# Graph layers of a GNN kernel: one add per slot for GCN, a later register load and interleaved statistics for SAGE

## Chip, cores and metric

The kernel runs on one core of a Trainium2 chip. The metric is the device time of one execution in microseconds, from the first to the last instruction and what lies around them. Three executions of the kernel before took 8181.11, 8188.31 and 8188.47 us; the median is 8188.31 us.

## What is computed

A graph of 50000 nodes and 25000 edges with 128 features per node passes through pre-norm residual blocks. Two of them concern this change. The first has three SAGE layers, the second three GCN layers:

```python
# SAGE, three times (inv_deg = 1 / max(deg, 1))
agg = segment_sum(h[src], dst, num_segments=N) * inv_deg
h = leaky_relu(agg @ Wl.T + b + h @ Wr.T, 0.01)
# GCN, three times (norm = dinv[src] * dinv[dst], every node has a loop to itself)
h = x @ W
out = segment_sum(h[src] * norm[:, None], dst, num_segments=n) + b
h = relu(out)            # the first layer adds the residual x @ Wr + br
```

After each block comes `x = x + h`, and the next block starts from the layer norm of x with a ReLU. An MLP block, an attention block and a last block follow; the change does not touch them.

## The kernel before

Every layer multiplies before it aggregates. A layer leaves two tables in DRAM: T, from which neighbours are gathered, and S, the node's own share. The next layer sets each node's aggregate to its row of S and adds the gathered rows of T. Nodes are cut into NB = 98 blocks of 512, of which each holds SUB = 4 tiles of 128 nodes. Edges, sorted by target, are cut into NC = 196 chunks of 128. A plan made on the chip lists NT = 588 steps, each a pair of one chunk and one tile, and takes SUB = 4 steps as a slot: 147 slots. `conv_layer` runs once for each of six layers, named here sage0 to sage2 and gcn0 to gcn2. In it each engine has a list of stages with a lag in slots, and `sweep` writes them out in order of the slot; an engine works strictly through its own list, and semaphores tie the engines together.

- GpSimd (POOL) gathers a chunk of T with an indirect DMA (L1297) into a ring of 16.
- SyncE (SP) issues every other transfer, each of 256 KB: the one-hot matrices of a slot (`load_hot`, L1317), the block of S (`prefill`, in `load_rows`, L1128) into a ring AG of RB = 56 blocks, and the stores (`store_rows`, L1132). Where a layer ends a block (sage2, gcn2: `ends`) it also loads and stores x; sage2 stores the transposed activation GT, gcn0 loads it (L1333), gcn2 stores HA.
- TensorE (PE): `work` reads the slot's four places in the gather ring and then the count of chunks it needs from the table `tabs` into registers, waits for the adds of two slots ago, runs three filler matmuls in the fill and throughout sage2 (L1391), and multiplies the four one-hot matrices with the gathered rows (L1399). `turn` transposes a finished block (L1412), `project` multiplies GT with the residual weight in gcn0 (L1419), `multiply` applies the next layer's weight (L1226 for two outputs of SAGE, L1431 for one).
- VectorE (DVE): `add` reads four addresses into registers and adds four tiles of 128x128 from PSUM into AG, each scaled by WS (L1466) and each after a wait for the one before it, as two steps may hit one tile. In ending layers `leak_row`, `join` (L1497), `stats` (L1504, L1510) and `invert` follow; `add_res` in gcn0, `take_bias` in sage1 and gcn1 (L1535).
- ScalarE (ACT): `evacuate`, `take` (L1616 for To, L1627 for So), and in ending layers `root` and `apply` (L1599). To, So and Hn are rings of two.

The first finished block is complete after OPEN = 51 slots. Up to there a layer only fills (here "the fill"); from there each slot also finishes a block ("the open part"). Loads of S end at slot 98 of 147, which halves the open part: in its first half S is still loaded, in its second not. Two waits matter below:

```python
it.wait_ring(act, st, 2)      # take: the store of To from two blocks ago has landed
it.wait(pe, added, SUB, -SUB) # work: the adds of the slot before the last are done
```

## Time and profile before

| | us |
|---|---|
| median of three runs | 8188.31 |
| range of the three | 8181.11 to 8188.47 |
| profiled execution | 8168.03 |
| span of its instructions | 8166.3 |
| sage2: slots 0 to 50, 50 to 98, 98 to 146 | 116.6, 294.8, 298.6 |
| gcn0, the same | 117.4, 213.7, 213.8 |
| gcn1, the same | 119.1, 204.8, 167.9 |
| gcn2, the same | 116.7, 228.4, 234.0 |

The stretches are cut at the first adds of slots 0, 50, 98 and 146 of a layer; divided by 50 or 48 they give the time of one slot. The six layers lie between 1763 and 5221 us of the span. In the view of stretches the columns are the stretch, its length, the busy time of each engine with its number of instructions, the granted TensorE clock as a share of full speed, the share of time that the 16 DMA engines were busy, and the rate. Matmuls overlap, so their busy time is more than what the array does.

### The profile page before, as it was taken

To read this page: it belongs to the slowest core of one execution; us is meant where nothing else is said; L and a number is where in the kernel's file an instruction comes from. 1 tells how busy PE (TensorE), PEld (TensorE's weight loads), DVE (VectorE), ACT (ScalarE), POOL (GpSimd) and SP (SyncE) were. 2 spreads that over 40 slices of the span, in tenths; PEclk is the share of its full clock that TensorE was granted. 3 is DMA by queue.
4 is the path that set the end of the run, shared out by engine and by line. 5 is a ranking of instruction groups with operands and counts; after the bars stand their busy time and mean duration, and the time that the engine had idled before them with its cause. 6 is when DMAs were issued, how large, how long until landed. Compare 5 with 4: busy or idle time off the path is not lost. (4 is left out here: it accounts for less than half of the span.)

```text
span 8166.3 us, 156189 instructions
## 1 busy us (share of the span) xinstructions
PE 6020.0 (74%) x31021; PEld 4238.6 (52%) x31118; DVE 5142.1 (63%) x17972; ACT 3086.1 (38%) x7991; POOL 3575.4 (44%) x3847
## 2 busy tenths in 40 slices
PE   6769977687979766667766744599999962334998
PEld 1334423566857645545656543488887632223554
DVE  7968779787757666644456667444444335555998
ACT  1522215442513157725614334323232420002887
POOL 1633316354343322142243332245454027776999
PEclk9989969899999988889999965699999975555999
DMA  5033310488788788778777787566665972222554
GB/s 207 1 130 122 119 74 1 167 295 265 264 269 280 240 290 287 256 246 292 247 254 249 249 284 250 189 193 188 192 188 170 328 263 59 60 59 81 164 166 136
DMA packets 885583, 1587.16 MB, mean 194 GB/s; under 512 B 128087, under 2 KB 234482, under 8 KB 884104
## 3 DMA queue, kind: packets, MB, share of 16 engines
q1 hardware_dynamic: 608358, 1158.24, 42.0%
q0 software_dynamic: 109888, 241.89, 11.2%
q10 hardware_dynamic: 167010, 182.94, 6.3%
q8 instruction: 172, 2.82, 0.2%
q14 instruction: 155, 1.27, 0.1%
HBM read 890.73 MB, written 694.61 MB: 194 GB/s over the span
## 5 line engine op out<-in xcount | busy, mean ns | idle before, releaser
L1297 POOL DMA_INDIRECT gcn_G<-T,by_dstother x588 | 559.7, 952 | 1180.6 <-PE gcn_psS L1399 757.9
L1297 POOL DMA_INDIRECT sage_G<-T,by_dstother x588 | 579.1, 985 | 1074.0 <-PE sage_psS L1399 757.0
L1466 DVE SCALAR_TENSOR_TENSOR gcn_AG<-gcn_psS,WS_dinv,gcn_AG 128x128 f32 x1764 | 618.3, 350 | 467.3 <-DVE gcn_AG L1466 248.2
L1466 DVE SCALAR_TENSOR_TENSOR sage_AG<-sage_psS,WS_inv,sage_AG 128x128 f32 x1764 | 617.9, 350 | 462.9 <-DVE sage_AG L1466 220.4
L1399 PE MATMUL gcn_psS<-gcn_G,gcn_OH 128*128 x3528 | 593.1, 321 | 379.2 <-DVE gcn_AG L1466 339.8
L1399 PEld LDWEIGHTS gcn_psS<-gcn_G,gcn_OH 128*128 128x128 f32 x3528 | 529.2, 225 | 464.8 <-issue 443.4
L881 PE MATMUL e_psS<-e_msg,e_same 128*128 128x136 f32 x392 | 156.3, 502 | 585.9 <-issue 430.8
L1755 ACT ACTIVATE mlp_HT<-mlp_psH,m_b 128x512 f32<-128x512 f32 x392 | 269.4, 687 | 772.5 <-PE mlp_psH L1704 772.5
L1399 PEld LDWEIGHTS sage_psS<-sage_G,sage_OH 128*128 128x128 f32 x3528 | 462.7, 196 | 128.5 <-issue 96.9
L1399 PE MATMUL sage_psS<-sage_G,sage_OH 128*128 x3528 | 489.6, 283 | 32.3 <-POOLq L1290 19.4
L1704 PEld LDWEIGHTS mlp_psH<-ident,mlp_R 128*128 128x128 f32 x3136 | 412.8, 192 | 188.3 <-issue 188.3
L1679 POOL DMA_INDIRECT mlp_R<-PRE,ridx x392 | 421.1, 1074 | 192.7 <-issue 110.0
L1737 DVE TENSOR_TENSOR mlp_X<-mlp_psO,mlp_X 128x512 f32<-128x512 f32 x98 | 67.7, 691 | 601.6 <-PE mlp_psO L1715 601.6
L881 PEld LDWEIGHTS e_psS<-e_msg,e_same 128*128 128x128 f32 x392 | 98.2, 311 | 644.3 <-issue 635.9
L1704 PE MATMUL mlp_psH<-ident,mlp_R 128*128 128x128 f32 x3136 | 414.1, 275 | 0.0
L1226 PE MATMUL sage_psO<-s_w,sage_hT 128*128 128x256 f32 x1568 | 380.9, 386 | 41.4 <-ACT sage_So L1623 24.9
L1701 PE MATMUL mlp_psH<-mlp_hT,m_w 128*128 128x512 f32 x784 | 403.0, 596 | 3.9 <-DMA mlp_R<-PRE,ridx 3.9
L778 POOL DMA_INDIRECT e_G<-KV,by_dstother x196 | 192.9, 984 | 413.6 <-SPq L769 348.7
L1715 PE MATMUL mlp_psO<-m_w,mlp_HT 128*128 128x128 f32 x3136 | 366.0, 275 | 0.0
L1616 ACT ACTIVATE gcn_To<-gcn_psO,dinv 128x128 f32<-128x128 f32 x784 | 223.8, 370 | 374.0 <-DMA T<-gcn_To 131.3
L1715 PEld LDWEIGHTS mlp_psO<-m_w,mlp_HT 128*128 128x128 f32 x3136 | 358.0, 192 | 0.0
L922 POOL DMA_INDIRECT pre_G<-in_edge_attr_dram,by_srcother x196 | 202.0, 1031 | 328.7 <-PE pre_psT L989 279.1
(375 smaller groups left out, 15351.8 us busy)
## 6 DMA issues: line engine op xcount, KB each, us to landing
gcn_OH<-OH SPq DMA_DIRECT2D x441, 256.0 KB
sage_AG<-S SPq DMA_DIRECT2D x294, 256.0 KB
T<-sage_To SPq DMA_DIRECT2D x294, 256.0 KB
S<-sage_So SPq DMA_DIRECT2D x294, 256.0 KB
sage_OH<-OH SPq DMA_DIRECT2D x294, 256.0 KB
gcn_AG<-S SPq DMA_DIRECT2D x294, 256.0 KB
PRE<-pre_rows SPq DMA_DIRECT2D x49, 1024.0 KB
T<-gcn_To SPq DMA_DIRECT2D x196, 256.0 KB
```

What stands on the lines that cost most here:

```text
L881: ins = nc.tensor.matmul(psS[s][0:EC, 0:W], same[:, s, :], values, start=True, stop=first)
L922: pool.indirect_dma_start(out=G[g % 2][:, m, :], out_offset=None, in_=table, in_offset=bass.IndirectOffsetOnAxis(ap=t["other"][:, c:c + 1] ...
L1226: last = nc.tensor.matmul(psO[2 * s + m // 2][:, m % 2 * 2 * D:(m % 2 + 1) * 2 * D], hT[:, s, m * P:(m + 1) * P], w, start=True, stop=True)
L1297: pool.indirect_dma_start(out=G[:, c % RG * D:(c % RG + 1) * D], out_offset=None, in_=T_in[:, :], in_offset=bass.IndirectOffsetOnAxis(ap=b ...
L1399: last = nc.tensor.matmul(psS[s][:, m * P:(m + 1) * P], OH[:, it.mod(4), m * P:(m + 1) * P], G[:, bass.ds(at[m], D)], start=True, stop=True)
L1466: nc.vector.scalar_tensor_tensor(here, psS[s][:, m * P:(m + 1) * P], WS[:, bass.ds(it.lin(SUB, m), 1)], here, ALU.mult, ALU.add)\
L1616: last = nc.scalar.activation(To[:, s, m, :], psO[s][:, m * P:(m + 1) * P], ACT.Copy, scale=k["dinv"][:, bass.ds(it.lin(SUB, m), 1)])
L1679: pool.indirect_dma_start(out=R[:, s % RL, m, :], out_offset=None, in_=pre, in_offset=bass.IndirectOffsetOnAxis(ap=k["ridx"][:, c:c + 1], ...
L1701: nc.tensor.matmul(psH[g][:, :], k["m_w1"][:, 0, g * P:(g + 1) * P], hT[:, u % 2, :], start=True, stop=True)
L1704: last = nc.tensor.matmul(psH[g][:, m * P:(m + 1) * P], R[:, u % RL, m, g * P:(g + 1) * P], k["ident"][:, :], start=False, stop=True, skip ...
L1715: last = nc.tensor.matmul(psO[s][:, m * P:(m + 1) * P], HT[:, s, g, m * P:(m + 1) * P], k["m_w2"][:, g, :], start=g == 0, stop=g == HG - 1)
L1755: nc.scalar.activation(HT[:, u % 2, g, :], psH[g][:, :], ACT.Relu, bias=k["m_b1"][:, g:g + 1]).then_inc(relud1, 1)
```

## The change

`conv_layer` now serves the SAGE layers alone. There `work` loads the count of gathered chunks after the wait and the fillers, not before them. In sage2 `add` and the statistics of a block alternate: an add of a tile, then the `bn_stats` of a tile, four times, and both now stand behind `leak_row` and `join`. sage2 no longer writes S: neither the four activations into So nor the store.

The GCN layers go through the new `conv_slots`. T holds rows scaled by dinv of their node; AG starts from T itself (from S in gcn2, where S = T + bias * root) and sums plain rows. `work` reads eight registers with one load: the places in the gather ring and the offsets of the four steps' tiles from the slot's first. It zeroes the PSUM bank with a matmul of zeros `zb` (128x512, bf16) in every slot, adds two more fillers in the fill, and lets the four products of 128x128 accumulate in the bank at those offsets. `add` reads one address and does one addition of 128x512. AG has one more block, for a slot that runs over the ring's end, which `fold` adds to the first. The scaling by dinv of the target moves behind the sum: `scale` on VectorE (128x512) in gcn0 and gcn1, `scale_row` on ScalarE (four of 128x128) in gcn2. gcn0 writes no S; gcn1 makes it on VectorE from T. To, So and Hn are rings of RO = 4, and most stages after the sum lag one slot more. The plan makes the new table of offsets.

```diff
@@ conv_layer, work (SAGE)
-                    need = pe.value_load(tabs[64:65, bass.ds(it.lin(), 1)], min_val=1, max_val=NC)
                     it.wait(pe, added, SUB, -SUB)
-                    if it.first < OPEN or ends and nxt:
+                    if it.first < OPEN or ends:
                         for _ in range(3):
                             nc.tensor.matmul(psS[s][:, :], k["filler"][:, 0:P], k["filler"][:, :], start=True,
                                              stop=True)
+                    need = pe.value_load(tabs[64:65, bass.ds(it.lin(), 1)], min_val=1, max_val=NC)
@@ conv_layer, VectorE (SAGE)
-                def add(it):
+                def add(it, meanwhile=None):
...
                           .then_inc(added, 1)
+                        if meanwhile is not None:
+                            measure(meanwhile, m)
...
+                if ends:
+                    stages += [(OPEN + 1, NB, leak_row), (OPEN + 1, NB, join),
+                               (both.start, len(both), add_stats),
...
+                               (both.start, NB, combine), (OPEN + 4, NB, invert)]
@@ conv_layer, take (sage2)
+                    if ends:
+                        for m in range(SUB):
+                            last = nc.scalar.activation(To[:, s, m, :], psO[s][:, m * P:(m + 1) * P], ACT.Copy,
+                                                        scale=k["dinv"][:, bass.ds(it.lin(SUB, m), 1)])
+                        last.then_inc(out, 1)
+                        return
@@ new conv_slots (GCN)
+                def work(it):
+                    s = it.mod(2)
+                    _, places = nc.values_load_multi_w_load_instructions(
+                        tabs[32:33, bass.ds(it.lin(2 * SUB), 2 * SUB)], engines=(mybir.EngineType.PE,), min_val=0,
...
+                    it.wait(pe, added, 1, -1)
+                    nc.tensor.matmul(psS[s][:, :], k["zb"][:, 0:P], k["zb"][:, :], start=True, stop=True)
+                    if it.first < OPEN:
+                        for _ in range(2):
+                            nc.tensor.matmul(psS[s][:, :], k["filler"][:, 0:P], k["zb"][:, :], start=False,
+                                             stop=True, skip_group_check=True)
+                    need = pe.value_load(tabs[64:65, bass.ds(it.lin(), 1)], min_val=1, max_val=NC)
+                    it.wait_ring(pe, oh)
+                    pe.wait_ge(arrived, need)
+                    for m in range(SUB):
+                        here = psS[s][:, bass.ds(to[m], P)] if m else psS[s][:, 0:P]
+                        last = nc.tensor.matmul(here, OH[:, it.mod(4), m * P:(m + 1) * P], G[:, bass.ds(at[m], D)],
+                                                start=False, stop=True, skip_group_check=True)
+                    last.then_inc(done, 1)
...
+                def add(it):
+                    s = it.mod(2)
+                    at = dve.value_load(tabs[0:1, bass.ds(it.lin(SUB), 1)], min_val=0, max_val=RB * SUB * D - D)
...
+                    it.wait(dve, done, 1, 1)
+                    it.wait(dve, added, 1, 0)
+                    here = AG[:, bass.ds(at, BLK)]
+                    nc.vector.tensor_tensor(here, here, psS[s][:, :], ALU.add).then_inc(added, 1)
...
+                def scale(it):
...
+                    nc.vector.tensor_tensor(A[:, s, :, :], ring(it).rearrange("p (k d) -> p k d", k=SUB),
+                                            weight[:, bass.ds(it.lin(SUB), SUB)].unsqueeze(2)
+                                            .broadcast_to([P, SUB, D]), ALU.mult).then_inc(scaled, 1)
...
+                def scale_row(it):
...
+                        last = nc.scalar.activation(Z[:, s, m, :], ring_tile(it, m), ACT.Relu,
+                                                    scale=weight[:, bass.ds(it.lin(SUB, m), 1)])
...
+                def take(it):
+                    it.wait_ring(act, st, RO)
...
+        conv_layer(nc, k, "sage2", by_dst, T[0], S[0], inv, g_w(0), T_out=T[1], gT_out=GT, x_in=a["x"], x_out=X1)
+        conv_slots(nc, k, "gcn0", by_dst, T[1], T[1], dinv, bias=k["g_b"][:, 0:1], w_next=g_w(1), T_out=T[0],
+                   w_res=g_w(3), res_bias=k["g_b"][:, 2:3], gT_in=GT)
```

Three places show what moves. On TensorE in the fill of a GCN layer, one slot before (ISA is a computation on registers, TENSOR_LOAD a load of registers from `tabs`):

```order
L1384 TENSOR_LOAD tabs
L1387 TENSOR_LOAD tabs
L1387 ISA x2
L1391 MATMUL gcn_psS<-filler 128x512 x3
L1399 ISA
L1399 MATMUL gcn_psS<-gcn_G,gcn_OH 128x128
```

and the same slot now:

```order
L1727 TENSOR_LOAD tabs
L1735 MATMUL gcn_psS<-zb 128x512
L1738 MATMUL gcn_psS<-zb,filler 128x512 x2
L1740 TENSOR_LOAD tabs
L1740 ISA x2
L1745 ISA
L1745 MATMUL gcn_psS<-gcn_G,gcn_OH 128x128
```

The second load has moved from ahead of the fillers to between them and the products.

On VectorE in the open part of gcn1, the end of one turn and the start of the next, before:

```order
L1535 SCALAR_TENSOR_TENSOR gcn_So<-gcn_To,dinv,g_row 128x128
L734 REGISTER_ALU
L734 COMPARE_AND_BRANCH
L734 UNCONDITIONAL_BRANCH
L734 ISA
L1457 TENSOR_LOAD tabs
L703 ISA
L1466 ISA
L1466 SCALAR_TENSOR_TENSOR gcn_AG<-gcn_psS,WS_dinv,gcn_AG 128x128
```

and now, at an ordinary turn of the same part:

```order
L1859 SCALAR_TENSOR_TENSOR gcn_So<-g_row,root,gcn_To 128x128
L1792 ISA
L1792 TENSOR_LOAD tabs
L1792 ISA x2
L706 REGISTER_ALU
L1802 ISA
L1802 TENSOR_TENSOR gcn_AG<-gcn_AG,gcn_psS 128x512
```

One addition of 128x512 stands where four of 128x128 stood, and two register computations stand between the load and it.

On VectorE in the open part of sage2, before:

```order
L1497 TENSOR_TENSOR sage_X<-sage_X,sage_Z 128x512
L1504 BN_STATS sage_st<-sage_X 128x6 x4
L703 REGISTER_ALU
L1510 BN_AGGR sage_mv<-sage_st 128x2 x4
L703 REGISTER_ALU x2
L1517 RECIPROCAL sage_rs<-sage_sd 128x4
L1519 SCALAR_TENSOR_TENSOR sage_nm<-sage_mv,sage_rs 128x4
L1457 ISA
L1457 TENSOR_LOAD tabs
L703 REGISTER_ALU
L1466 ISA
L1466 SCALAR_TENSOR_TENSOR sage_AG<-sage_psS,WS_inv,sage_AG 128x128
```

and now:

```order
L1497 SCALAR_TENSOR_TENSOR sage_nm<-sage_mv,sage_rs 128x4
L1458 SCALAR_TENSOR_TENSOR sage_Z<-sage_AG 128x512
L1465 TENSOR_TENSOR sage_X<-sage_X,sage_Z 128x512
L1431 TENSOR_LOAD tabs
L1440 ISA
L1440 SCALAR_TENSOR_TENSOR sage_AG<-sage_psS,WS_inv,sage_AG 128x128
L1471 BN_STATS sage_st<-sage_X 128x6
L1440 ISA
L1440 SCALAR_TENSOR_TENSOR sage_AG<-sage_psS,WS_inv,sage_AG 128x128
L1471 BN_STATS sage_st<-sage_X 128x6
```

The load now follows `join`, a long instruction, and a `bn_stats` stands between two adds.

## Rows read from the trace of the kernel before

**Rows 1.** The head of the page.
```profile
span 8166.3 us, 156189 instructions
```
**Rows 2.** Stretches: sage1, sage2 (two), gcn0 (three), gcn1 (two), gcn2 (two).
```profile
2392.60:2562.60 170.00, 156.51 (x936) 129.90 (x936) 126.08 (x327) 59.55 (x137) 61.77 (x64) 1.00 0.94 305
...
2880.50:3175.30 294.80, 180.34 (x1021) 150.66 (x1034) 193.06 (x746) 191.34 (x598) 65.27 (x65) 0.84 0.87 294
3175.30:3473.90 298.60, 189.59 (x1088) 158.40 (x1104) 195.91 (x768) 214.46 (x672) 51.94 (x52) 0.85 0.79 262
3534.90:3652.30 117.40, 83.90 (x540) 63.61 (x548) 70.10 (x200) 0.00 (x0) 69.74 (x74) 0.99 0.86 263
3652.30:3866.00 213.70, 168.07 (x1040) 127.13 (x1040) 101.78 (x239) 122.98 (x399) 61.72 (x66) 0.98 0.90 301
3866.00:4079.80 213.80, 170.95 (x1052) 130.99 (x1053) 103.19 (x240) 131.79 (x432) 48.11 (x51) 0.97 0.78 249
...
4228.60:4433.40 204.80, 138.86 (x944) 122.61 (x943) 118.08 (x372) 79.36 (x229) 61.35 (x65) 0.93 0.79 254
4433.40:4601.30 167.90, 127.16 (x959) 112.71 (x960) 120.42 (x384) 83.68 (x244) 49.59 (x52) 0.99 0.75 243
...
4741.60:4970.00 228.40, 98.29 (x392) 84.41 (x392) 159.03 (x697) 105.36 (x268) 65.73 (x68) 0.52 0.87 286
4970.00:5204.00 234.00, 97.32 (x376) 83.69 (x376) 163.37 (x720) 113.03 (x289) 45.90 (x49) 0.50 0.71 227
```
**Rows 3.** The same for L1466 alone: four adds a slot.
```profile
4970.00:5204.00 234.00, 67.30 (x192) 0.50 0.71 227
```
**Rows 4.** Groups by line, gcn1, second half: count, busy, mean ns, idle before and releasers.
```profile
L1466 DVE SCALAR_TENSOR_TENSOR gcn_AG<-gcn_psS,WS_dinv,gcn_AG 128x128 f32 x192 | 67.3, 351 | 38.0 <-DVE gcn_AG L1466 23.0 <-issue 7.9 <-PE gcn_psS L1399 6.4
L1616 ACT ACTIVATE gcn_To<-gcn_psO,dinv 128x128 f32<-128x128 f32 x196 | 55.9, 368 | 80.6 <-DMA T<-gcn_To 49.9 <-issue 19.3 <-PE gcn_psO L1431 7.1
```
**Rows 5.** Order of time, gcn1, second half: start, length, engine, line, [idle before].
```profile
4520.96 0.33 SPq L1132 DMA_DIRECT2D T<-gcn_To  x1
...
4523.57 1.15 PE L1399 MATMUL gcn_psS<-gcn_G,gcn_OH 128*128 x8 [1.40 <-DVE gcn_AG L1466]
4524.56 0.60 PE L1412 MATMUL gcn_psT<-ident,gcn_AG 128*128 128x128 f32 x4
...
4525.00 1.06 PE L1431 MATMUL gcn_psO<-g_w,gcn_hT 128*128 128x128 f32 x8
...
4526.32 0.88 ACT L1616 ACTIVATE gcn_To<-gcn_psO,dinv 128x128 f32<-128x128 f32 x3 [3.82 <-DMA T<-gcn_To]
```
**Rows 6.** Order of time, sage2, one turn of ScalarE and TensorE.
```profile
3000.57 1.14 ACT L1616 ACTIVATE sage_To<-sage_psO,dinv 128x128 f32<-128x128 f32 x4 [1.21 <-PE sage_psO L1431]
...
3001.58 1.16 ACT L1627 ACTIVATE sage_So<-sage_psO,dinv 128x128 f32<-128x128 f32 x4
...
3004.50 1.12 PE L1412 MATMUL sage_psT<-ident,sage_Hn 128*128 128x128 f32 x4 [2.25 <-ACT sage_Hn L1599]
...
3005.41 1.92 PE L1431 MATMUL sage_psO<-g_w,sage_hT 128*128 128x128 f32 x8
...
3007.46 1.14 ACT L1616 ACTIVATE sage_To<-sage_psO,dinv 128x128 f32<-128x128 f32 x4 [1.08 <-PE sage_psO L1431]
```
**Rows 7.** Order of time, the fill of gcn0.
```profile
3592.80 0.82 PE L1391 MATMUL gcn_psS<-filler 128*128 128x512 bf16 x3 [0.96 <-DVE gcn_AG L1466]
...
3593.46 1.05 PE L1399 MATMUL gcn_psS<-gcn_G,gcn_OH 128*128 x8
```
**Rows 8.** Order of time, gcn0, open part: the residual product.
```profile
3703.74 1.02 PE L1419 MATMUL gcn_psR<-gcn_gT,g_w 128*128 128x512 f32 x2
```
**Rows 9.** Groups by line: gcn2's open part, VectorE.
```profile
L1497 DVE TENSOR_TENSOR gcn_X<-gcn_X,gcn_Z 128x512 f32<-128x512 f32 x95 | 64.7, 681 | 0.0
```
**Rows 10.** Groups by line, from the page: an addition out of PSUM.
```profile
L1737 DVE TENSOR_TENSOR mlp_X<-mlp_psO,mlp_X 128x512 f32<-128x512 f32 x98 | 67.7, 691 | 601.6 <-PE mlp_psO L1715 601.6
```
**Rows 11.** Groups by line: sage1's open part, both halves.
```profile
L1399 PEld LDWEIGHTS sage_psS<-sage_G,sage_OH 128*128 128x128 f32 x768 | 94.1, 191 | 34.3 <-issue 32.9
```

535 lines of the change are left out of this document (370 added, 165 removed).

## The prediction, made before the changed kernel ran

> **What bounds the kernel now.** The profiled execution took 8168.03 us around a span of 8166.3 us [rows 1], 20 us under the median of the three runs, 8188.31 us. I read the stretches first: the six aggregating layers are cut at the first adds of slots 0, 50, 98 and 146, so a length divided by 50 or 48 is the time of one slot [rows 2], and the view of the adds alone confirms the count, 192 adds in 48 slots [rows 3]. Then come, per stretch, the groups by line with what ended the idle time, and the order of time for a few turns.
>
> The fill takes 117.4 / 50 = 2.35 us a slot. VectorE sets it: an add is 0.35 us, and the wait for the one before leaves 0.16 us idle, three times a slot (23.0 us over 144 such waits in 48 slots [rows 4]). The four come to 4 x 0.35 + 3 x 0.16 = 1.88 us, and 0.4 us of register load and loop stands ahead of them. TensorE is released by these adds [rows 7].
>
> The open parts differ. Sage1's first half takes 170.0 / 48 = 3.54 us a slot with the DMA engines busy 0.94 of the time at 305 GB/s: the highest share of the layers, and my mark for what transfers can do. Sage2 takes 6.14 and 6.22 us, at shares of 0.87 and 0.79. Gcn0 takes 4.45 us in both halves, gcn1 4.27 and 3.50, gcn2 4.76 and 4.88 [rows 2].
>
> - In gcn1 ScalarE waits for its own stores: 49.9 of 167.9 us on the store of T [rows 4]. One store was issued at 4520.96 and the activation that needs its buffer started at 4526.32, 5.4 us later [rows 5]. With a ring of two that lag is longer than a slot. Gcn0 has the same pattern with two stores.
> - In sage2 the chain goes round ScalarE and TensorE: To at 3000.57, So from 3001.58 for 1.0 us, root and apply, transposes at 3004.50, product at 3005.41 and To again at 3007.46, 6.89 us [rows 6]. Both matmul groups ran at half clock there (1.92 us for a product that takes 1.06 us in [rows 5]); the granted clock is 0.84 to 0.85 of 2.4 GHz over the stretch.
> - In gcn2 VectorE works without a long gap: 163.4 of 234.0 us busy, and the rest are the waits between adds and the load. TensorE's clock is 0.50 to 0.52 there, the 1.2 GHz level, and TensorE has time [rows 2].
>
> **Sage2.** Dropping So takes 1.0 us from the chain [rows 6]. Transposes to next To last 2.96 us there at half clock; at full clock 1.45 us would do. With the clock at half for some 0.3 of the time (0.85 = 1 - 0.5 x 0.3), shorter turns give back perhaps 0.1 us. So 6.22 - 1.0 - 0.1 = 5.1 us. VectorE's own loop shortens too: the 0.16 us gaps (0.5 us a slot) fill with statistics, and `leak_row` and `join` no longer stand between the add and the statistics; it stays below 5 us, so it is hidden, and would cost at most those 0.5 us if it did not shorten. The need-load behind the fillers lies in TensorE's idle time here (2.25 us before the transposes [rows 6]); worth nothing. In the first half the bytes count as well: 294 GB/s x 6.14 us = 1.81 MB a slot, less 0.26 MB of S, is 1.54 MB, or 5.1 us at 305 GB/s; with both limits close I take 5.2. Gain: 294.8 - 48 x 5.2 = 45 us and 298.6 - 48 x 5.1 = 54 us, together 99 us; bounds 60 (rates stay at 294 and 262 GB/s) and 135 (full clock, 4.7 us).
>
> **Gcn0.** The store waits go with So and the ring of four. Next is TensorE: products 0.99, transposes 0.44 (starts at 4523.57, 4524.56, 4525.00 [rows 5]), `multiply` 0.9, `project` 0.85 (two in 1.02 us with the tail [rows 8]), and the new zero matmul a third of 0.82 us less the tail, 0.21 [rows 7]: 3.4 us. To it come gaps for register loads. Sage1, which TensorE already bounds, shows 34.3 us of such idle time before the products in 96 slots, 0.36 us each, here partly covered by the zero matmul [rows 11]. That is 3.65 us. Bytes: 301 x 4.45 = 1.34 MB less 0.26 is 1.08 MB, 3.54 us at 305 GB/s. VectorE: 0.69 + 0.68 for add and `scale`, 0.75 for `add_res`, about 0.8 exposed: 2.9 us, hidden. I take 3.7 and 3.65 us: 36 + 39 = 75 us; bounds 50 (4.0 us) and 100 (3.4 us).
>
> **Gcn1.** No byte is saved: 254 x 4.27 = 1.08 MB needs 3.55 us in the first half. VectorE decides the second: four adds (1.88 us) become one addition out of PSUM, 0.69 us [rows 10], and one `scale`, 0.68 us, priced by `join` [rows 9]. `take_bias` stays. Busy time thus goes from 120.4 / 48 = 2.51 to 2.48 us, idle time from 0.99 to 0.5, and the one-value load with its check puts two register computations ahead of the add, which I price at 0.25 us (from nothing, if it hides, to 0.5). That makes 3.3 us; first half 3.65. Gain 30 + 10 = 40 us; bounds 5 (4.2 and 3.5 us) and 65.
>
> **Gcn2.** VectorE: 4.88 - 1.88 + 0.69 + 0.25 = 3.93 us. ScalarE takes `scale_row`, four activations at 0.25 to 0.48 us in place of 0.6, and stays near 3.3 to 3.8 us, just hidden. TensorE at 1.2 GHz gets 0.43 us more and is hidden. First half: 286 x 4.76 = 1.36 MB, 4.46 us at 305 GB/s, so 4.5. Gain 12 + 46 = 58 us; bounds 10 and 75 us.
>
> **The fills.** In the GCN fills VectorE drops to some 1.5 us, and TensorE's sequencer takes over. The load of the count can no longer run during the wait for the adds; before, the products followed the first filler by 0.66 us [rows 7], now fillers and load make about 1.2 us, and with products and the other load the turn is some 2.25 us: 5 us a layer, 15 in all. It could be 2.1 (transfers: 263 GB/s at 0.86) or 2.6, from +35 to -35 us. In the SAGE fills the later load delays the products by 0.6 us, but VectorE is busy 1.88 us with the previous slot, so nothing. In sage0's and sage1's open parts there are no fillers and the load only changes places with a wait already met: nothing, or 5 us lost. The longer lag adds about one slot to each GCN layer: 10 us lost.
>
> A row and a page on shared resources: `join`, with two SBUF inputs, takes 681 ns beside the gathers of gcn2 [rows 9], no more than the 691 ns of the addition with one input in PSUM [rows 10]. The Trainium skill, "SBUF — State Buffer", section "SBUF: two separate sides", has VectorE with two SBUF inputs and a GpSimd operation that reads SBUF exclude each other, the loser blocking for the whole instruction. If it held for these gathers, `scale` would lose some 0.2 us a slot, 20 us over gcn0 and gcn1; the trace does not show it, and I count none.
>
> **Sum.** 99 + 75 + 40 + 58 + 15 - 10 = 277 us. On the profiled execution that is 7891 us, on the median 7911 us. I forecast 7910 us.
>
> **Rivals.**
>
> Transfers refuse (16%). If the DMA engines give in each stretch only the rate of today, first halves of gcn1 and gcn2 gain nothing, gcn2's second needs 1.1 MB / 227 GB/s = 4.8 us, gcn1's second stays. Left are sage2 with 60 and gcn0 with 33 + 35: less the 10 us, 118 us, 8070 us. For it: the rates of open parts lie at 227 to 262 GB/s where S is not loaded. Against it: the rates are low because few transfers are asked for; sage1 gets 305.
>
> More than that (16%). Sage2's clock stays at 2.4 GHz (4.7 us), fills reach the transfer limit, gcn0 3.4, gcn1 3.1, gcn2 3.7 us: 277 + 35 + 20 + 24 + 10 + 11, or 375 us: 7815 us.
>
> Slower (4%). The mechanism is the need-load behind the fillers. If a register load waited until TensorE's queued matmuls had drained, each fill slot would be the three fillers 0.66, the load 1.0, the products 1.05 and the next load 0.6: 3.3 us, in all six layers, 300 x 0.95 = 285 us lost. Gcn0 would need 4.8 us (33 us lost) and gcn1 3.9 us in both halves (none gained), sage2 and gcn2 would keep 99 + 58. Net 71 us slower: 8260 us. It decides once the fill slot passes 3.05 us. Against it: sage1's gap of 0.36 us a slot [rows 11] is too short for two loads behind a drained array.
>
> It does nothing (3%): all freed waits come back as others, 8188 us.
>
> **Chances.** Forecast 61%, with its own range 7840 to 8000 us. The range leaves out the last two rivals and the tails: 7800 to 8075 us. About 0.2% (16 us) is what a measurement of this kernel can tell from no change. Faster 0.93, same 0.03, slower 0.04.
>
> **What would show it.** Right: sage2's turn near 5.1 us with no So; in gcn0 ScalarE's idle time before To no longer ended by stores, TensorE busy almost throughout; gcn1 at the sage1 rate in its first half and at VectorE's 3.3 us in its second; gcn2's VectorE turn 3.9 us; GCN fills 2.25 us a slot. Wrong: fill slots above 2.5 us, `scale` or `join` longer than 0.7 us, rates that stay under 260 GB/s where S is still loaded, or a layer whose ScalarE still waits for stores with four buffers.

## The result, and the profile after

The changed kernel takes 7796.28 us, the median of four runs (7785.56 to 7800.17), against 8186.69 us before (four runs): a ratio of 0.9525, 95% interval 0.9512 to 0.9538. The forecast was 7910 us with a range of 7800 to 8075 us, so the kernel is 390 us faster where 277 us was said, and lies 4 us below the range. The profiled execution took 7800.17 us.

The page's head line and the view of stretches of the changed kernel, cut at the first adds of the same slots: sage0 (two halves), sage2 (two), gcn0 (fill, two halves), gcn1 (two), gcn2 (two). The columns are those of [rows 2].

```profile
span 7798.5 us, 152851 instructions
```

```profile
1902.50:2076.90 174.40, 155.49 (x939) 130.87 (x940) 127.23 (x288) 84.30 (x227) 65.03 (x65) 1.00 0.88 295
2076.90:2233.20 156.30, 150.31 (x960) 135.25 (x959) 124.37 (x288) 88.55 (x238) 55.68 (x52) 1.00 0.75 265
...
2863.50:3114.30 250.80, 161.91 (x1035) 129.17 (x1033) 192.41 (x749) 148.73 (x432) 65.10 (x65) 0.92 0.91 304
3114.30:3381.00 266.70, 165.83 (x1104) 139.33 (x1104) 195.33 (x769) 167.66 (x483) 51.66 (x52) 0.89 0.74 247
3432.50:3548.80 116.30, 97.94 (x551) 60.20 (x549) 34.37 (x50) 0.00 (x0) 69.69 (x74) 0.99 0.86 265
3548.80:3703.40 154.60, 152.92 (x1063) 128.28 (x1063) 96.81 (x142) 81.91 (x222) 64.69 (x64) 1.00 0.99 340
3703.40:3861.60 158.20, 158.20 (x1107) 133.43 (x1106) 98.80 (x145) 87.92 (x241) 52.57 (x52) 1.00 0.84 258
...
4003.40:4161.70 158.30, 128.31 (x980) 109.86 (x980) 109.63 (x273) 83.17 (x226) 64.34 (x64) 1.00 0.97 323
4161.70:4308.80 147.10, 129.74 (x1010) 111.61 (x1009) 113.33 (x289) 87.88 (x240) 56.08 (x52) 1.00 0.86 279
...
4449.70:4644.30 194.60, 123.75 (x441) 87.36 (x440) 125.13 (x553) 137.96 (x412) 63.87 (x66) 0.54 0.98 333
4644.30:4844.90 200.60, 126.16 (x425) 88.60 (x423) 129.36 (x577) 145.63 (x434) 48.81 (x51) 0.50 0.81 267
```

Against the rows of before ([rows 2]) that gives this account of the 368 us between the two spans:

| part | forecast gain, us | measured gain, us |
|---|---|---|
| sage2, open part | 99 | 44.0 + 31.9 = 75.9 |
| gcn0, open part | 75 | 59.1 + 55.6 = 114.7 |
| gcn1, open part | 40 | 46.5 + 20.8 = 67.3 |
| gcn2, open part | 58 | 33.8 + 33.4 = 67.2 |
| GCN fills | 15 | 1.1 + 2.8 + 0.2 = 4.1 |
| sage0, open part | 0 | 7.2 + 5.9 = 13.1 |
| from a layer's slot 146 on | -10 | 1.8 + 9.6 + 4.2 - 0.9 + 8.7 = 23.4 |
| everything else | 0 | 2.1 |

For sage0's row, the same two stretches of the kernel before:

```profile
1905.90:2087.50 181.60, 157.87 (x940) 132.68 (x941) 127.35 (x289) 80.88 (x223) 65.94 (x65) 0.99 0.86 284
2087.50:2249.70 162.20, 154.04 (x963) 135.64 (x962) 125.01 (x287) 86.15 (x243) 52.55 (x52) 1.00 0.73 257
```

Three things are to be read. TensorE is busy through gcn0's second half (158.20 of 158.20 us) at 3.30 us a slot, not at 3.65. Gcn0's first half moves 340 GB/s, far above the 305 GB/s that I had taken for a mark. And sage2's second half is longer than its first, though it moves fewer bytes.

The order of time shows one turn of TensorE in gcn0 (start, length, engine, line):

```profile
3619.82 1.05 PE L1745 MATMUL gcn_psS<-gcn_G,gcn_OH 128*128 x8
...
3620.71 0.60 PE L1754 MATMUL gcn_psT<-ident,gcn_A 128*128 128x128 f32 x4
...
3621.15 1.02 PE L1762 MATMUL gcn_psR<-gcn_gT,g_w 128*128 128x512 f32 x2
...
3622.01 1.05 PE L1772 MATMUL gcn_psO<-g_w,gcn_hT 128*128 128x128 f32 x8
...
3622.90 0.38 PE L1735 MATMUL gcn_psS<-zb 128*128 128x512 bf16 x1
...
3623.12 1.05 PE L1745 MATMUL gcn_psS<-gcn_G,gcn_OH 128*128 x8
```

From start to start: 0.89 + 0.44 + 0.86 + 0.89 + 0.22 = 3.30 us, with no gap between groups. The kernel before had this group by line in gcn0's first half, with To waiting for stores:

```profile
L1616 ACT ACTIVATE gcn_To<-gcn_psO,dinv 128x128 f32<-128x128 f32 x176 | 50.2, 368 | 84.5 <-DMA S<-gcn_So 61.5 <-DMA T<-gcn_To 12.7 <-issue 7.0
```

In the changed kernel To waits for TensorE alone:

```profile
L1923 ACT ACTIVATE gcn_To<-gcn_psO,dinv 128x128 f32<-128x128 f32 x176 | 50.3, 368 | 49.5 <-PE gcn_psO L1772 49.5
L1745 PEld LDWEIGHTS gcn_psS<-gcn_G,gcn_OH 128*128 128x128 f32 x384 | 50.2, 191 | 4.6 <-issue 2.9
```

The weight loads ahead of the products wait 4.6 us in 48 slots, 0.10 us each; sage1's waited 0.36 us ([rows 11]). Gcn1, which has no `project`, is another matter. In its first half they wait 0.91 us a slot:

```profile
L1745 PEld LDWEIGHTS gcn_psS<-gcn_G,gcn_OH 128*128 128x128 f32 x384 | 46.5, 191 | 43.5 <-issue 43.3
```

### The profile page after: what moved, and what is told of

It reads as the page before. It is cut to its first block and busy times, and to the rows that moved or that the text cites. A ratio compares the mean times of both kernels' runs of the same rounds, so it can differ in the third digit from the quotient of the medians.

```text
span 7798.5 us, 152851 instructions
## 1 busy us (share of the span) xinstructions
PE 6078.8 (78%) x31386; PEld 4173.3 (54%) x31386; DVE 4944.6 (63%) x16851; ACT 2981.2 (38%) x7501; POOL 3593.3 (46%) x3847
## 5 line engine op out<-in xcount | busy, mean ns | idle before, releaser
L1653 POOL DMA_INDIRECT gcn_G<-T,by_dstother x588 | 577.4, 982 | 900.5 <-PE gcn_psS L1745 520.2
L1440 DVE SCALAR_TENSOR_TENSOR sage_AG<-sage_psS,WS_inv,sage_AG 128x128 f32 x1764 | 618.6, 351 | 339.1 <-DVE sage_AG L1440 178.2
L1745 PEld LDWEIGHTS gcn_psS<-gcn_G,gcn_OH 128*128 128x128 f32 x3528 | 512.2, 220 | 310.7 <-issue 306.4
L1802 DVE TENSOR_TENSOR gcn_AG<-gcn_AG,gcn_psS 128x512 f32 x441 | 303.4, 688 | 525.8 <-PE gcn_psS L1745 482.1
L1384 PE MATMUL sage_psS<-sage_G,sage_OH 128*128 x3528 | 506.6, 288 | 73.0 <-issue 42.5
L1229 PEld LDWEIGHTS sage_psO<-s_w,sage_hT 128*128 128x128 f32 x1568 | 282.4, 190 | 77.4 <-issue 40.2
```

The costliest lines, as they stand in the source:

```text
L1229: last = nc.tensor.matmul(psO[2 * s + m // 2][:, m % 2 * 2 * D:(m % 2 + 1) * 2 * D], hT[:, s, m * P:(m + 1) * P], w, start=True, stop=True)
L1384: last = nc.tensor.matmul(psS[s][:, m * P:(m + 1) * P], OH[:, it.mod(4), m * P:(m + 1) * P], G[:, bass.ds(at[m], D)], start=True, stop=True)
L1440: nc.vector.scalar_tensor_tensor(here, psS[s][:, m * P:(m + 1) * P], WS[:, bass.ds(it.lin(SUB, m), 1)], here, ALU.mult, ALU.add)\
L1653: pool.indirect_dma_start(out=G[:, c % RG * D:(c % RG + 1) * D], out_offset=None, in_=T_in[:, :], in_offset=bass.IndirectOffsetOnAxis(ap=b ...
L1745: last = nc.tensor.matmul(here, OH[:, it.mod(4), m * P:(m + 1) * P], G[:, bass.ds(at[m], D)], start=False, stop=True, skip_group_check=True)
L1802: nc.vector.tensor_tensor(here, here, psS[s][:, :], ALU.add).then_inc(added, 1)
```

## The experiments

Each was run in three rounds beside the kernel before; ratios are to that kernel in the same set. The changed kernel has 0.9525 (0.9512 to 0.9538).

| kernel | median, us | ratio, 95% interval |
|---|---|---|
| e1_ring2 | 7938.97 | 0.9686, 0.9661 to 0.9711 |
| e2_before_ring4 | 8013.04 | 0.9779, 0.9758 to 0.9800 |
| e17_before_ring4_all | 8008.00 | 0.9774, 0.9758 to 0.9791 |
| e13_gcn0_store | 7824.57 | 0.9546, 0.9527 to 0.9566 |
| e8_extra_load | 7813.12 | 0.9528, 0.9505 to 0.9550 |
| e8b_two_loads | 8004.11 | 0.9774, 0.9757 to 0.9792 |
| e18_early_loads | 7766.13 | 0.9480, 0.9464 to 0.9496 |
| e3_need_first | 7804.53 | 0.9517, 0.9501 to 0.9533 |
| e16_both_waits | 7821.89 | 0.9550, 0.9534 to 0.9567 |
| e4_no_alternate | 7836.31 | 0.9555, 0.9539 to 0.9571 |
| e5_sage2_S | 7891.04 | 0.9620, 0.9603 to 0.9636 |
| e6_straight | 7758.70 | 0.9457, 0.9441 to 0.9472 |
| e14_pad | 7777.39 | 0.9497, 0.9481 to 0.9513 |
| e9_gcn2_fillers | 7807.73 | 0.9531, 0.9513 to 0.9548 |
| e15_sage_ring4_straight | 7653.63 | 0.9345, 0.9329 to 0.9361 |
| e19_gcn_straight | 7634.02 | 0.9317, 0.9300 to 0.9333 |

Layer by layer I compare the stretches of the traces. Where a layer is that of the changed kernel in several kernels, its stretches repeat within some 2 us in sage0, sage1 and gcn0 and within 4 in gcn1; sage2's vary from 251 to 263 us and from 267 to 276 us in eight traces (means 258 and 271), gcn2's second half from 193 to 201 us. The layers of the kernel before vary more: in its own trace, e2's and e17's, where nothing touched them, sage0's open part takes 343.8, 347.5 and 350.7 us and sage2's 593.4, 595.9 and 601.7. Smaller differences say nothing.

### The rings of four, or the single add?

**e1_ring2**

```diff
-            To = tile(ph, "To", RO)        # RO = 4
+            To = tile(ph, "To", RS)        # RS = 2, also So, Hn and their semaphores
```

> The changed kernel with To, So and Hn of the GCN layers in rings of two again; all else stays. Theory (the stores bound gcn0 and gcn1 before, and four buffers free them): a store lands 5.4 us after its issue, which comes some 1.4 us after To begins, so a turn can't be shorter than (1.4 + 5.4) / 2 = 3.4 to 3.5 us: gcn0 goes from 3.22 and 3.30 us a slot to 3.4 to 3.6, gcn1 from 3.30 and 3.06 to 3.4 to 3.6, ScalarE's idle time before To is again ended by the store of T, and the kernel is 25 to 60 us slower. Rival (with the stores of S gone, one store lands in time even with two buffers): less than 10 us in all.

**e2_before_ring4**

```diff
+    R2 = 4 if name in ("gcn0", "gcn1") else 2
-            To, So = tile(ph, "To", 2), tile(ph, "So", 2)
+            To, So = tile(ph, "To", R2), tile(ph, "So", R2)
```

> The kernel before, with To and So in rings of four in gcn0 and gcn1 and nothing else changed. Theory (the ring is most of the gain of these two layers): gcn0's first half goes from 4.45 us a slot to about 3.95 (its 1.34 MB at the 340 GB/s that the changed kernel reached), its second half from 4.45 to 3.3 to 3.5 (TensorE), gcn1's first half from 4.27 to 3.3 to 3.5, its second half stays at VectorE's 3.5: 90 to 120 us faster than before. Rival (the single add is what frees TensorE's turn, the stores are only late because the turn is): under 40 us faster.

**e17_before_ring4_all** is e2 with one more ring:

```diff
+    R3 = 4 if name == "gcn2" else 2
-            X, Z, Hn = tile(ph, "X", RX), tile(ph, "Z", 2), tile(ph, "Hn", 2)
+            X, Z, Hn = tile(ph, "X", RX), tile(ph, "Z", 2), tile(ph, "Hn", R3)
```

> The kernel before with To and So of gcn0 and gcn1 and also Hn of gcn2 in rings of four; still four adds a slot. Theory (in gcn2 the ring frees the first half, where Hn's stores land late beside the loads of S, and the single add the second, where VectorE bounds): gcn2's first half falls from 228 to 215 to 225 us, since VectorE's four adds keep 4.6 us a slot, its second half stays at 230 to 235; 170 to 190 us faster than before in all. Rival (the ring alone frees the first half): 195 to 205 us there.

The four corners, first and second half in us (the corner "four adds, rings of two" is the kernel before; in gcn0 it and e2 also write S):

| | gcn0 | gcn1 | gcn2 |
|---|---|---|---|
| four adds, rings of two (before) | 213.7, 213.8 | 204.8, 167.9 | 228.4, 234.0 |
| four adds, rings of four (e2; e17 for gcn2) | 163.8, 149.4 | 155.9, 156.7 | 229.7, 235.4 |
| one add, rings of two (e1) | 178.2, 174.0 | 191.9, 166.2 | 228.5, 194.9 |
| one add, rings of four (changed kernel) | 154.6, 158.2 | 158.3, 147.1 | 194.6, 200.6 |

In gcn0 and gcn1 the rings alone bring 114.3 + 60.1 = 174 of the 182 us. On top of them the rest of the rewrite, one add, one more matmul and in gcn0 no S, shortens gcn0's first half by 9 us and lengthens its second by 9, as e2's turn of 3.11 us there lacks the zero matmul's 0.22 us. In gcn1 it costs 2 and gives 10. But the gains don't add up: without the rings (e1 against the kernel before) the rewrite gives 35.5 + 39.8 us in gcn0, which no longer writes S, and 12.9 + 1.7 us in gcn1, which still does, 90 us in all. So much of the 182 us either edit can bring. How gcn0's 75 us divide between the dropped S and the single add was not run apart. Undoing the rings (e1) costs 39 us in gcn0 and 53 in gcn1, and To waits for its store again. The groups by line of ScalarE in e1, gcn0's first half:

```profile
L1924 ACT ACTIVATE gcn_To<-gcn_psO,dinv 128x128 f32<-128x128 f32 x172 | 49.2, 369 | 91.6 <-DMA T<-gcn_To 83.9 <-PE gcn_psO L1773 7.7
```

Both theories' sums were short. E1 was to be 25 to 60 us slower and is 143: some 120 in the three GCN layers (gcn2 gives 28 of them) and the rest mostly in sage2, which is the same in both. E2 was to gain 90 to 120 us and gained 174 in the two layers. In e1, gcn1's first half takes 4.0 us a turn, not 3.6; the store ends 46.1 of the 105.9 us that ScalarE is idle there before To.

Gcn2 differs. Its first half needs both edits: the ring alone gives nothing, the turn stays at 4.8 us with VectorE's four adds in it, and the single add alone gives nothing either, since then Hn waits for its stores. ScalarE in gcn2's first half, in e1:

```profile
L1913 ACT ACTIVATE gcn_Hn<-gcn_X,gcn_nm,gcn_rs 128x128 f32<-128x128 f32 x173 | 71.2, 481 | 82.7 <-DMA HA<-gcn_Hn 82.7
```

and in the changed kernel, where Hn waits for nothing and ScalarE's waits are for VectorE:

```profile
L1912 ACT ACTIVATE gcn_Hn<-gcn_X,gcn_nm,gcn_rs 128x128 f32<-128x128 f32 x174 | 71.0, 478 | 0.0
L1893 ACT ACTIVATE gcn_Z<-gcn_AG,dinv 128x128 f32 (+1 forms) x192 | 61.3, 390 | 56.9 <-DVE gcn_X L1829 55.8 <-DVE gcn_AG L1802 1.1
```

Together they give 34 us. The second half is the single add's (234.0 to 194.9 in e1), and e17's first half misses the 215 to 225 us expected of it.

### What transfers can do

The stretches of gcn0's two halves in e2:

```profile
3657.70:3821.50 163.80, 155.48 (x1036) 125.42 (x1037) 101.85 (x239) 123.55 (x402) 61.33 (x65) 1.00 1.05 392
3821.50:3970.90 149.40, 148.80 (x1052) 125.02 (x1052) 100.01 (x240) 132.16 (x435) 48.51 (x52) 1.00 1.01 358
```

With both stores and both loads, 392 GB/s flow. **e13_gcn0_store** puts S's bytes back into the changed kernel:

```diff
                     store_rows(sp, T_out, To[:, it.mod(RO), :, :], it, st[it.mod(RO)])
+                    if proj:
+                        store_rows(sp, S_out, To[:, it.mod(RO), :, :], it, ss[it.mod(RO)])
```

> The changed kernel with gcn0 storing To a second time, into S, which nobody reads: the bytes and the issue of the dropped store without the activations of So. Theory (gcn0's first half stands at the transfers' limit, share 0.99 at 340 GB/s): it goes from 3.22 to about 3.95 us a slot, 35 us slower, and the second half, share 0.84, stays under 3.45 (0 to 7 us). Rival (TensorE's 3.3 us is the limit in both halves, the transfers would give more): under 10 us in all.

```profile
3558.80:3722.20 163.40, 157.08 (x1051) 126.71 (x1066) 96.62 (x142) 77.35 (x218) 63.96 (x64) 1.00 1.04 388
```

Gcn0's first half takes 163.4 us at 388 GB/s, 8.8 us more, not 35; the second 159.7. So a share of 0.99 in the view of stretches wasn't the end: 340 GB/s stood beside 0.99, 388 beside 1.04. The byte's price was about a quarter of what I had expected. The Trainium skill, "Perfetto Trace Analysis", section "Roofline", counts 358 GB/s as 100% of a core's share and holds some 120% for what a single core can reach; the 305 GB/s of sage1 lie below both figures, and the runs agree with 392 GB/s, 109% by that count.

### What register loads cost

**e8_extra_load**

```diff
                     _, places = nc.values_load_multi_w_load_instructions(...)
+                    _, _ = nc.values_load_multi_w_load_instructions(...)   # the same eight
```

> The changed kernel with TensorE's load of eight registers made twice in every slot of the three GCN layers. Theory (in gcn0's open part TensorE's queue runs ahead of the array and hides register loads, in the fills the queue is what bounds the slot): the fills go from 2.33 to 2.9 to 3.1 us a slot, 85 to 115 us for the three; gcn0's open part stays within 5 us; gcn1's and gcn2's, which have fewer matmuls to hide it, lose up to 30 us each. Rival (my forecast: each load leaves a gap of the array, 0.2 to 0.4 us a slot): gcn0's open part loses 25 to 50 us too.

The trace has no second load: the compiler dropped it as unused, so the program is the changed kernel's. Its 7813.12 us against 7796.28 shows how far two sets differ. The edit was made again so that both loads are used:

```diff
+                    _, again = nc.values_load_multi_w_load_instructions(...)   # the same eight
-                          for x in places[SUB:2 * SUB]]
+                          for x in again[SUB:2 * SUB]]
```

> The changed kernel with TensorE's load of eight registers made twice in every slot of the three GCN layers; the products take their places in the gather ring from the first and their offsets from the second, so that both are kept (in the earlier try the compiler dropped the second, unused load). Theory (in gcn0's open part TensorE's queue runs ahead of the array and hides register loads; in the GCN fills the queue bounds the slot): each fill goes from 116.4 to 140 to 155 us, gcn0's open part stays within 5 us, gcn1's and gcn2's lose up to 30 us each. Rival (my forecast: each load leaves a gap of the array): gcn0's open part loses 25 to 50 us too. Second rival (the fills stand at what transfers give, 0.86 of the DMA engines' time): the fills stay at 116 us.

Stretches of gcn0 in e8b, fill and both halves:

```profile
3436.20:3585.00 148.80, 96.48 (x540) 60.09 (x548) 34.39 (x50) 0.00 (x0) 70.06 (x74) 0.99 0.72 210
3585.00:3772.30 187.30, 164.01 (x1049) 127.37 (x1065) 97.06 (x142) 81.95 (x222) 67.74 (x64) 0.98 0.88 279
3772.30:3956.10 183.80, 167.13 (x1091) 129.80 (x1106) 98.94 (x146) 87.91 (x240) 54.49 (x52) 1.00 0.74 221
```

Each fill grows by 32 us, 0.65 us a slot; the added load takes 0.67 us in the queue, from its start to that of the next (3501.01 to 3501.68). So TensorE's own instruction queue bounds the GCN fills, as the theory had it. In the open part gcn0 loses 32.7 and 25.6 us, 0.68 and 0.53 a slot. The theory had said under 5, and the rival, my forecast's gap before the products, 25 to 50: the theory missed, and that gap is there once a load is added. In gcn0's first half the weight loads ahead of the products now wait 36.6 us, not 4.6:

```profile
L1748 PEld LDWEIGHTS gcn_psS<-gcn_G,gcn_OH 128*128 128x128 f32 x384 | 48.1, 195 | 36.6 <-issue 36.3
```

So the queue hides the loads that the changed kernel has in gcn0, but with next to nothing to spare: nearly all of one more load shows in the turn. Gcn1 loses 21 and 23 us; gcn2, bounded elsewhere, nothing.

The queue's own records in the changed kernel's GCN fill (start, length, operation, line) account for the turn of 2.33 us:

```
3503.36   0.78 TENSOR_LOAD   1727  eight registers
3504.16   0.10 LDWEIGHTS     1735
3504.21   0.48 TENSOR_LOAD   1740  the count
3504.74   0.15 FUSED_REGOPS  1740
3504.95   0.02 SEQ_ASSERT    1740
3505.03   0.05 EVENT_SEMAPHORE 1742
3505.14   0.04 FUSED_REGOPS  1745  and three more, with the products
3505.69   0.77 TENSOR_LOAD   1727  the next slot's
```

**e18_early_loads** stands on e15 (below) and issues the loads of the next slot ahead of `multiply`:

```diff
-                stages += [(lag, NB, turn), (lag + (2 if inner else 1), NB, multiply)]
+                stages += [(lag, NB, turn), (0, SLOTS - 1, lambda it: fetch(it.later(1))),
+                           (lag + (2 if inner else 1), NB, multiply)]
```

> The fastest version so far (rings of four and straight VectorE code in the SAGE layers, 7653.6 us), with TensorE's register loads for the next slot, in all six layers, issued ahead of the next layer's product and not behind it. Theory (sage1's gap of 0.36 us ahead of its products is these loads, issued behind the wait for that product's input; ahead of it they run while the array still works): sage1's open part falls from 170 + 172 us to 155 + 158, sage0's and gcn0's by 0 to 5, gcn1's first half by 0 to 10, the fills stay: 25 to 45 us faster than 7653.6. Rival (the load simply delays the product by as much): within 10 us.

It is 113 us slower than e15, where 25 to 45 us faster was expected. Sage1's gap ahead of its products was indeed these loads: here it is 4.4 us in the first half against 27.4 in the changed kernel. But only 3.6 us of the 170 are won, for the wait moves to `multiply`. In gcn1's first half the same gap falls from 44.5 us (e15) to 2.3, and the half from 160.3 to 149.5 us; its second half gets longer, from 146.7 to 153.5. In sage2 the loads land on the ring of ScalarE and TensorE: 216.6 + 221.1 us become 278.9 + 288.4, 1.35 us a slot. The granted clock falls with it, from 0.97 and 1.00 to 0.87 and 0.88, and what of the 1.35 us is the clock's was not separated. TensorE in the order of time, sage2 in e18:

```profile
2904.14 0.66 PE L1403 MATMUL sage_psT<-ident,sage_Hn 128*128 128x128 f32 x4 [1.50 <-ACT sage_Hn L1560]
2906.55 2.04 PE L1415 MATMUL sage_psO<-g_w,sage_hT 128*128 128x128 f32 x8 [1.76 <-ACT sage_hT L1545]
```

From transposes to product it is 2.41 us, against 0.90 in the changed kernel (3206.25 to 3207.15). The queue's records between them are a load of 1.27 us, one of 0.62 and the check, 0.28 us; the loads sit behind the transposes that wait for Hn.

### SAGE: what S, the alternation, and two moved waits are worth

**e3_need_first**

```diff
+                    need = pe.value_load(tabs[64:65, ...], min_val=1, max_val=NC)
                     it.wait(pe, added, SUB, -SUB)
                     ... three fillers ...
-                    need = pe.value_load(tabs[64:65, ...], min_val=1, max_val=NC)
```

> The changed kernel with the SAGE layers' load of the count ahead of the wait and the fillers again. Theory (the moved load gave sage0 its unforeseen 13 us, from 3.78 and 3.38 us a slot to 3.63 and 3.26): sage0's open part is 10 to 15 us longer, sage1 and the fills stay within 3 us, sage2 within 10. Rival (sage0's gain has another source, since its TensorE waits for ScalarE's So there): every layer within 3 us, sage2 within 10.

Sage0's halves are 174.2 and 156.6 us, sage1's 169.6 and 170.5: nothing moved. The place of this load in the SAGE layers, which the change's name mentions, is worth nothing there; in the GCN layers it was not tried apart. Sage0's 13 us came from elsewhere. What moved there is a wait that I had not read out of the diff: `take` waited for the stores of T and S ahead of To, and now for T's alone, for S's behind To. The view of waits of ScalarE in sage0's open part (total us, times, longest), before:

```profile
ACT sage_To L1611 <- DMA S<-sage_So: 160.4, 86, 6.0
```

and in the changed kernel:

```profile
ACT sage_To L1567 <- DMA T<-sage_To: 130.7, 79, 4.9
```

**e16_both_waits**

```diff
                     it.wait_ring(act, st, 2)
+                    if inner and row_bias is None:
+                        it.wait_ring(act, ss, 2)
                     ... To ...
-                        it.wait_ring(act, ss, 2)
```

> The changed kernel with sage0's ScalarE waiting for the stores of both T and S ahead of To, as before; the change had moved the second wait behind To. Theory (this is the source of sage0's 13 us: before, To waited 160 us for S's store in 86 blocks, after it 131 us for T's): sage0's open part is 10 to 15 us longer, all else the same. Rival (the order of the two waits changes nothing, since the block needs both): within 3 us.

Sage0's halves: 181.6 and 159.3 us, 7.2 and 3.0 more. So the order of the waits is worth 10 us. The first half is back at its old length, of the second's 5.9 us half is explained; as sage0 of the kernel before varies by 7 us from trace to trace, the 3 us that are left say little.

**e4_no_alternate**

```diff
-                               (both.start, len(both), add_stats),
-                               (both.stop, NB - len(both), lambda it: stats(it.later(len(both)))),
+                               (OPEN + 3, NB, stats),
```

> The changed kernel with sage2's statistics in one piece behind the four adds again, instead of alternating with them; S stays dropped. Theory (VectorE isn't the bound of sage2 at 4.0 us of work in 5.2, and the pauses of 6 to 10 us at each jump back of its last loop depend on where that loop's code lies): the first half stays within 8 us, the pauses are gone, and the second half is 20 to 30 us shorter. Rival (the alternation is what shortened sage2's turn): the first half is 20 to 30 us longer, the second 0 to 30 us longer.

**e5_sage2_S**

```diff
                         last.then_inc(out, 1)
+                        for m in range(SUB):
+                            last = nc.scalar.activation(So[:, s, m, :], psO[s][:, m * P:(m + 1) * P], ACT.Copy, ...)
+                        last.then_inc(outS, 1)
```

> The changed kernel with sage2 writing S again: four activations into So and the store, in rings of two as before; the alternation stays. (The fillers' moving operand is the zero tile here, to make room.) Theory (dropping So took 1.0 us from the ring of ScalarE and TensorE): sage2's halves go back to about 6.1 us a slot, 75 to 100 us slower in all. Rival (alternation and later load gave most of it): under 30 us slower.

Sage2's halves in us: before 294.8 and 298.6; e4 (no S, no alternation) 275.1 and 277.4; the changed kernel 258 and 271 in the mean; e5 (S and alternation) 288.9 and 311.7. So S alone is 41 us (49 against the slowest trace of the kernel before), not 99. Taking it out of e5, beside the alternation, is 72: the two edits don't add up. The alternation, which I had written off as hidden, gives 17 + 6 us as it stands. But the changed kernel and e5 have the pauses that follow and e4 has none, so the alternation's worth without them is larger (e14 and e6, next).

### The pauses of VectorE

In sage2's second half the groups by line give `leak_row` 37.2 us of idle time, 32.8 of them with no releaser. The order of time shows one:

```profile
3200.03 0.69 DVE L1458 SCALAR_TENSOR_TENSOR sage_Z<-sage_AG 128x512 f32 x1 [10.31 <-issue]
```

VectorE's own records around it, with the jump back of the loop over eight slots:

```
3189.56   0.16 SCALAR_TENSOR_TENSOR 1497
3189.64   0.06 COMPARE_BRANCH       737
3195.02   0.06 FUSED_REGOPS         737
3195.13   0.05 FUSED_REGOPS         706
3199.91   0.07 FUSED_REGOPS         1458
3200.03   0.69 SCALAR_TENSOR_TENSOR 1458
```

Such a jump costs 0.23 us in sage2's first half, and at most 0.3 us in all six layers before. In the second half all four cost 3.6 to 5.3 us, and a further 2.3 to 4.7 us pass a few instructions on: 30.7 us. In the view of the DMA queues, the window 3189:3381 with the four jumps has this row (packets, MB, share):

```profile
q14 instruction: 23, 0.19, 0.3%
```

Of its 23 packets of 8 KB, two start within 3.5 us of each of the four jumps (3190.8 and 3193.1 for the one above), and more before the second pause ends. So instructions are fetched during the pauses. What decides whether a loop has to fetch them, its length or its place, the next run tells.

**e14_pad**

```diff
+                if ends:
+                    for _ in range(40):
+                        dve.sem_inc(passed, 1)
                 both = range(OPEN + 3, min(OPEN + 3 + NB, 2 + SLOTS))
```

> The changed kernel with 40 semaphore increments of VectorE ahead of sage2's slots, which move the code of its loops and cost about 3 us once. Theory (the pauses at the jumps back depend on where the last loop's code lies): the four pauses of 3.6 to 5.3 us and those behind them shrink or vanish, or appear in the first half's loop; sage2's second half 20 to 30 us shorter if they vanish. Rival (they depend on the loop's own length and content): they stay, within 5 us.

**e6_straight**

```diff
-                sweep(dve, stages, cuts=[2 + NB, OPEN + 1 + RB], unroll=8 if ends else 4)
+                sweep(dve, stages, cuts=[2 + NB, OPEN + 1 + RB], loop=not ends, unroll=4)
```

> The changed kernel with VectorE's program of sage2 written out without loops. Theory (the four jumps back in sage2's second half cost 3.6 to 5.3 us each and another 2.3 to 4.7 us a few instructions on, 30.7 us in all, for VectorE's instructions are fetched anew there): both kinds of pause go, the second half falls from 267 to about 240 us, the first stays within 8 us, 20 to 30 us faster in all. Rival (the pauses hide other waits, or straight code has to be fetched just as late): within 10 us.

Sage2's two halves in e14:

```profile
2862.10:3117.60 255.50, 166.56 (x1036) 134.06 (x1033) 192.52 (x748) 147.61 (x428) 63.50 (x64) 0.89 0.89 295
3117.60:3358.10 240.50, 162.82 (x1104) 136.55 (x1104) 194.55 (x769) 167.27 (x486) 52.52 (x52) 0.94 0.84 276
```

and the second in e6:

```profile
3109.20:3347.30 238.10, 158.26 (x1088) 133.82 (x1104) 188.53 (x769) 165.77 (x483) 51.39 (x52) 0.95 0.84 275
```

Forty semaphore increments ahead of the layer take all pauses away, without touching a loop; no jump back in e14's sage2 costs more than 0.26 us. The packets go with them. E14's window 3195:3358, with its four jumps of the same loop, has:

```profile
q14 instruction: 2, 0.02, 0.0%
```

So it is the place of the code that decides. The Trainium skill, "Runtime: NRT & Kernel Launch", section "Instruction fetch mechanics", has a taken branch stall for a fetch when its target lies outside the two 16 KiB pages at hand. The traces agree: the loop that paused (269 records a turn) and the one that didn't (271) differ in place, and moving it by 40 instructions was enough. Without the pauses sage2 takes 496.0 us (e14) or 493.7 (e6): 97 to 100 us under before, and 56 to 59 under e4, which is what the alternation is worth there, once S is gone. Straight code also shortened sage2's fill from 117.3 to 108.2 us, so VectorE and its loop, not the moved load, bound the SAGE fills.

### Gcn2's clock, and the fastest version

**e9_gcn2_fillers**

```diff
-                    if it.first < OPEN:
+                    if it.first < OPEN or ends:
```

> The changed kernel with the two filler matmuls in every slot of gcn2, not in its fill alone. Theory (gcn2's turn of 4.05 and 4.18 us holds 0.8 to 1.1 us in which VectorE waits for products made at the 1.2 GHz level; with more work TensorE is granted 2.4 GHz): the granted clock rises from 0.5 to over 0.9, VectorE's turn falls to 3.7 to 3.8 us, 20 to 40 us faster. Rival (the clock stays at 0.5, and the fillers lengthen TensorE's turn of 2.6 us by 0.9): VectorE waits longer, 20 to 60 us slower.

```profile
4465.20:4657.50 192.30, 119.99 (x530) 75.90 (x538) 124.91 (x554) 137.99 (x412) 66.28 (x66) 0.78 0.99 336
4657.50:4854.00 196.50, 116.47 (x508) 76.05 (x517) 129.30 (x578) 145.72 (x434) 48.10 (x50) 0.76 0.84 273
```

The granted clock rises from 0.54 and 0.50 to 0.78 and 0.76, part of the time at 2.4 GHz, and the time stays. VectorE's idle time before its adds that products end falls from 39.4 and 51.1 us to 35.8 and 36.4, and idle time with no releaser grows from 19.3 and 8.4 to 21.5 and 19.9. Neither theory's number came. As the fillers also lengthen TensorE's turn, the run doesn't show what the clock alone would give.

**e15_sage_ring4_straight**

```diff
-        To = tile(ph, "To", 2)
+        To = tile(ph, "To", RO)     # So and their semaphores too
-                sweep(dve, stages, cuts=[2 + NB, OPEN + 1 + RB], unroll=8 if ends else 4)
+                sweep(dve, stages, cuts=[2 + NB, OPEN + 1 + RB], loop=False)
```

> The changed kernel with To and So of the SAGE layers in rings of four and VectorE's program of all SAGE layers written out without loops. (The fillers' moving operand is the zero tile, to make room.) Theory (sage0's and sage2's To wait for stores, 131 and 50 us in the trace of the changed kernel, and sage2's second half for code): sage0's open part 174 + 156 falls to 165 + 155, sage2's 251 + 267 to 235 + 235, each SAGE fill by 9 us: 60 to 100 us faster than the changed kernel. Rival (the waits for stores only stand where another wait would be): only the 30 to 40 us of the straight program.

Its stretches of sage2's open part:

```profile
2791.60:3008.20 216.60, 153.82 (x1021) 117.71 (x1034) 186.47 (x749) 148.27 (x431) 63.80 (x64) 0.97 1.00 351
3008.20:3229.30 221.10, 148.18 (x1088) 125.38 (x1104) 188.67 (x769) 165.22 (x480) 51.42 (x52) 1.00 0.91 298
```

Sage0's halves take 145.2 and 146.4 us, 3.05 us a slot with TensorE busy throughout the second; sage2's turns are 4.51 and 4.61 us at a clock of 0.97 and 1.00. The kernel is 143 us under the changed kernel, where 60 to 100 were expected. To's wait for its store, 36.4 us in the changed kernel's sage2 first half, is gone. Against the changed kernel sage2 gives 80 us of it, sage0 39 and the SAGE fills 31. The theory had left out that the clock can come back with shorter turns; how much of sage2's part is the clock's was not separated from the ring's, nor in sage0 the ring's from the straight code's. The fillers' zero operand, which e5 and e18 have too, is not what raised the clock: theirs is 0.82 to 0.88 in sage2.

**e19_gcn_straight** is e15 with `loop=False` in `conv_slots` too:

```diff
-                sweep(dve, stages, cuts=[2 + NB, OPEN + 1 + RB, 2 + SLOTS - NC // SUB - 2], unroll=8 if ends else 4)
+                sweep(dve, stages, cuts=[2 + NB, OPEN + 1 + RB, 2 + SLOTS - NC // SUB - 2], loop=False)
```

> The same fastest version with VectorE's program of the GCN layers written out without loops too. Theory (gcn2 is bounded by VectorE, whose turn holds some 0.25 us of loop every eighth slot and register arithmetic in each): gcn2's halves fall from 193 + 195 us by 3 to 12 each, gcn1's second half by 0 to 5, fills and gcn0 stay (TensorE and its queue bound them): 5 to 30 us faster than 7653.6. Rival (straight code is fetched late where VectorE is the bound): slower by up to 20 us.

Gcn2's halves go from 192.9 and 195.2 to 180.8 and 187.8 us, all else stays. So VectorE's program has a share in gcn2's turn, 19.5 us by this run. At 7634.02 us this is the fastest version: 2.1% under the changed kernel (162 us), 6.8% under the kernel before.

## Why the prediction was wrong, step by step

**The direction** held, and of the mechanism that stores and S had to come off the path. The size was short by 113 us. Between the two traces 91 of them can be placed: gcn0 gained 40 us more than forecast, the layer ends 33, gcn1 27, sage0 13 and gcn2 9, while sage2 gained 23 less and the GCN fills 11. (The medians lie 390 us apart, the traces 368.)

**The step that failed first** is in the part on gcn0: to TensorE's matmuls "come gaps for register loads", 0.25 us net of cover, taken from sage1. In gcn0 the loads run under queued matmuls and the gap is not there: 3.30 and, with 46 turns in 48 slots, 3.22 us a slot, not 3.65. The rest of the term, 0.1 us, is products counted at 0.99 us start to start that take 0.89. Over 96 slots the two are 24 and 10 of the 40 us. The row of sage1 was real but of another order of instructions: there the queue waits for `multiply`'s input and reaches the loads late (e18). The fear was not idle either: one more load brings the gap back (e8b).

**Gcn1** was priced in its first half by bytes, 3.55 us at 305 GB/s taken as 3.65, and took 3.30 at 323 GB/s. The gap for register loads, which the prediction did not price here, is there (43.5 us in 48 slots, and e18 takes it away). The second half was given to VectorE: 2.48 + 0.5 + 0.25 us are 3.23 and not 3.3, and the trace has 2.36 busy and 0.70 idle, 3.06. The ring, of which that half's price says nothing, brings more of it alone (e2, 11 us) than the single add alone (e1, 2 us).

**The mark for transfers** of 305 GB/s was a rate that nothing had asked to be higher. It set the price of the first halves of gcn1, gcn2 and sage2, and I gave 16% to a rival in which the rates of before stay. The runs show 340 in the changed kernel and 392 in e2; that rival falls.

**Layer ends** were given at 10 us lost for the longer lag and measured at 23 gained. What I left out is that the blocks behind slot 146 run at the new turn too: sage2's end went from 61.1 to 51.5 us, and with S back (e5) it is 64.0.

**Sage2** was to gain 99 and gained 76. The total without the pauses, 97 to 100, is close, but by luck, for the split is another: S first 41, then the alternation 56 to 59, where I had given S and the clock everything and the alternation nothing. S was priced at 1.0 us a slot and is 0.43 without the alternation and 0.75 beside it. The trace before has no pause like the 31 us of this one; the place of code had not been among the causes I went through.

**Gcn2** was to gain 12 + 46 and gained 33.8 + 33.4 us: that the totals are near is chance. VectorE's 3.93 us for the second half is 4.18 in this trace and 4.0 to 4.1 in most others. The first half, 4.05 and not 4.5, is the mark for transfers again. I had not seen that there both edits are needed.

**The GCN fills** were to gain 15 and gained 4. That TensorE's queue takes over was right (e8b); the turn is 2.33, not 2.25 us. The rival that is slower needed 3.05 and falls; its terms, 285 + 33 + 10 us lost and 157 kept, add up to 171 us slower and not 71, 8359 us.

**Sage0** got nothing and gained 13: the order of two waits in `take` that my list of changes lacked. The moved load was forecast at nothing and is worth nothing (e3).

**Scale and the shared port**: `scale` takes 692 ns in gcn0 and 707 in gcn1's first half beside the gathers, little more than `join`'s 681 ([rows 9]); the exclusion that the Trainium skill, "SBUF — State Buffer", section "SBUF: two separate sides", describes does not show for them in this trace either.

The rival "more than that", 7815 us, is nearest in time. Of its steps gcn0's 3.4 us and gcn1's 3.1 were met or nearly so (3.22 and 3.30; 3.30 and 3.06); the clock of sage2, faster fills and gcn2's 3.7 did not come. Gcn0 and gcn1 of the kernel before were bound by the lag of stores through rings of two, more wholly than I had put it. One bound doesn't follow from its own working: with the rates of 294 and 262 GB/s sage2 gains some 90 us, not 60.

## What to carry to other kernels

When ScalarE's or another engine's idle time is ended by its own store, price the ring alone first: here two more buffers gave 174 of the 182 us that two layers gained, and the rewrite, which alone gives 90, added 8 to them. Before a row's gap is carried from one layer to another, look at what stands ahead of it in the engine's queue. After any change to a long loop, look at the time behind each jump back: code that only moved can cost more than the edit gave.

## What was not expected of the hardware

- A jump back of VectorE's loop in sage2 costs 0.23 us, or 6 to 10 us with what follows, and 40 instructions more ahead of the layer switch between them (30.7 us to none).
- The same core moved 392 GB/s, at a share of 1.05, where its busiest layer had shown 305 at 0.94.
- One more register load of TensorE, of eight registers, costs 0.65 us a slot where the queue bounds it, 0.5 to 0.7 us in gcn0, where the array seemed to, and nothing in gcn2.
- Gcn2's halves keep their times to within some 4 us while TensorE's granted clock goes from about 0.5 to 0.77.
- Open: what bounds gcn1's first half (323 GB/s at a share of 0.97, TensorE busy 128 of 158 us). Loads issued earlier took 11 us off it (e18) and one more load a slot added 21 (e8b), so the loads in TensorE's queue have a part in it. Open too is what else bounds gcn2.
